# Dense graph attention: weights as the larger of two exponentials, and sums in halves of 260 columns that carry the denominator

## The diff under test

Before, VectorE makes the exponent of each pair in three operations (the sum held under a ceiling, its leaky form, less the peak), ScalarE takes one exponential, and VectorE multiplies by the counts. Now ScalarE takes two exponentials, of the logit with slope 1 and of that with slope 0.2, both less the peak, with the source's part as the bias; VectorE takes the larger, and in one operation holds it at 1 and multiplies by the counts. The features lie beside 8 columns of ones in rows of 520 (`AW`), and each pair of tiles is two products of 260 columns with the same weights; the target tiles go in groups of four, four and two, each tile in two PSUM banks, and each is copied out as it is done. The rows `s_row` and `t_row` are no longer spread at the head of `dense_attention` but during `sort_records`, by ScalarE and by six products between those of the sort. The peak row is worked out straight from PSUM.

```diff
-def sort_records(m, nc, lanes_out, src_out):
+def sort_records(m, nc, lanes_out, src_out, st, s_row, t_row):
...
+        diagonal = [m.stage[:, :, :].rearrange("p s d -> p (s d)")[:, 0:NP], m.rows[:, :, :].rearrange("p g d -> p (g d)")[:, 0:NP]]
+        bank_row = [m.ps[:, 1 + 3 * o:4 + 3 * o, :].rearrange("p a n -> p (a n)")[:, 0:NP] for o in range(2)]
+        diagonal_set, spread = sem("diagonal_set"), sem("spread")
+        st3 = st[:, :].rearrange("p (t k) -> p t k", k=2)
         with nc.Block() as block:
@@ -701,9 +706,28 @@
                 v.tensor_scalar(lanes_out[:, :], whole[:, NCB:2 * NCB], -1.0, None, ALU.add)
                 v.tensor_copy(src_out[:, :], whole[:, 0:NCB])
+            @block.scalar
+            def _(a):
+                for o in range(2):
+                    for t in range(T):
+                        last = a.activation(diagonal[o][:, t * P:(t + 1) * P], m.ident[:, :], ACT.Copy, scale=st3[:, t, o:o + 1])
+                    last.then_inc(diagonal_set, 1)
+                for o, row in enumerate((s_row, t_row)):
+                    a.wait_ge(spread, o + 1)
+                    a.activation(row, bank_row[o], ACT.Copy)
...
             @block.tensor
             def _(pe):
+                def spread_row(o):
+                    pe.wait_ge(diagonal_set, o + 1)
+                    for at in range(0, NP, D):
+                        end = min(at + D, NP)
+                        last = pe.matmul(bank_row[o][:, at:end], m.ones[:, :], diagonal[o][:, at:end], start=True, stop=True)
+                    last.then_inc(spread, 1)
                 for j in range(EC):
+                    if j in (EC // 3, 2 * EC // 3):
+                        spread_row(j // (EC // 3) - 1)
                     u = j % RING
...
-def dense_attention(m, nc, st, counts, slabs, slab_in):
...
+def dense_attention(m, nc, st, s_row, t_row, counts, slabs, slab_in):
...
+    TOGETHER = 4
+    HALF = AW // 2
...
+        marked = [rows[:, 0:NP], rows[:, NP:2 * NP]]
+        top_row = rows[:, 2 * NP:3 * NP]
+        plain = [m.region[:, 2 * NP:3 * NP], m.region[:, 3 * NP:4 * NP]]
+        peak_row, steep_row, flat_row = t_row, s_row, top_row
+        steep, flat = marked, plain
+        diagonal = m.stage[:, :, :].rearrange("p s d -> p (s d)")[:, 0:NP]
+        h_and_one = m.own[:, 0:T * AW].rearrange("p (t w) -> p t w", w=AW)
+        top, low, small = sb("top", [P, T]), sb("low", [P, 1]), sb("small", [P, T])
+        h_in, ones_set, diagonal_set, spread, row_set, turned = (
+            sem(n) for n in ("h_in", "ones_set", "diagonal_set", "spread", "row_set", "turned"))
+        plain_set, marked_set, topped, exponents_set = (sem(n) for n in ("plain_set", "marked_set", "topped", "exponents_set"))
+        low_set, small_set = sem("low_set"), sem("small_set")
...
         with nc.Block() as block:
             @block.sync
             def _(sp):
-                sp.dma_start(m.own[:, :].rearrange("p (t d) -> p t d", d=D),
-                             m.h_table.rearrange("(t p) d -> p t d", p=P)).then_inc(h_in, 16)
+                sp.dma_start(h_and_one[:, :, 0:D], m.h_table.rearrange("(t p) d -> p t d", p=P)).then_inc(h_in, 16)
                 for j in range(2):
                     sp.dma_start(*slabs[j]).then_inc(slab_in[j], 16)
                 for o in range(T):
                     sp.wait_ge(plain_set, o + 1)
                     sp.dma_start(m.count_table[o * P:(o + 1) * P, :], plain[o % 2]).then_inc(stored[o % 2], 16)
                 for j in range(2, R8 + 1):
-                    sp.wait_ge(rest_sum, needs(j))
+                    if needs(j) < T:
+                        sp.wait_ge(rest_sum, needs(j))
+                    else:
+                        sp.wait_ge(summed, T)
                     sp.dma_start(*slabs[j]).then_inc(slab_in[j], 16)
                 for b in range(2):
                     sp.wait_ge(stored[b], 16 * (T // 2))
+            @block.gpsimd
+            def _(pool):
+                pool.memset(h_and_one[:, :, D:AW], 1.0).then_inc(ones_set, 1)
             @block.vector
             def _(v):
                 ch = Chain(v, dve)
-                v.memset(low[:, :], -BIG)
-                def diagonals(out, column):
-                    for t in range(T):
-                        last = v.tensor_scalar(out[:, t * P:(t + 1) * P], m.ident[:, :], column(t), None, ALU.mult)
-                    last.then_inc(diag_set, 1)
-                diagonals(diag_a, lambda t: st3[:, t, 1:2])
-                diagonals(diag_b, lambda t: st3[:, t, 0:1])
-                v.wait_ge(row_set, 1)
+                v.memset(low[:, :], -BIG).then_inc(low_set, 1)
+                v.tensor_scalar(small[:, :], st3[:, :, 1], 0.2, None, ALU.mult).then_inc(small_set, 1)
                 for o in range(T):
                     v.wait_ge(marked_set, o + 1)
                     ch.link(v.tensor_tensor(marked[o % 2], marked[o % 2], t_row, op=ALU.min))
                     v.tensor_reduce(top[:, o:o + 1], marked[o % 2], AX.X, ALU.max).then_inc(topped, 1)
                 v.wait_ge(topped, T)
-                diagonals(diag_a, lambda t: top[:, t:t + 1])
-                v.wait_ge(row_set, 3)
-                ch.link(v.tensor_tensor(peak_row, s_row, top_row, op=ALU.add))
+                ch.link(v.scalar_tensor_tensor(out=top[:, :], in0=top[:, :], scalar=-BIG / 2, in1=top[:, :], op0=ALU.is_gt, op1=ALU.mult))
+                for t in range(T):
+                    last = v.tensor_scalar(diagonal[:, t * P:(t + 1) * P], m.ident[:, :], top[:, t:t + 1], None, ALU.mult)
+                last.then_inc(diagonal_set, 1)
+                v.wait_ge(spread, 1)
+                ch.link(v.tensor_tensor(peak_row, s_row, bank_row(0), op=ALU.add))
                 ch.link(v.scalar_tensor_tensor(out=peak_row, in0=peak_row, scalar=0.2, in1=peak_row, op0=ALU.mult, op1=ALU.max))
-                def ask(d):
-                    z = logit[d % 2]
-                    ch.link(v.scalar_tensor_tensor(out=z, in0=top_row, scalar=st3[:, d, 1:2], in1=s_row,
-                                                   op0=ALU.min, op1=ALU.add))
-                    ch.link(v.scalar_tensor_tensor(out=z, in0=z, scalar=0.2, in1=z, op0=ALU.mult, op1=ALU.max))
-                    v.tensor_tensor(z, z, peak_row, op=ALU.subtract).then_inc(asked, 1)
-                ask(0)
+                ch.link(v.scalar_tensor_tensor(out=flat_row, in0=s_row, scalar=0.2, in1=peak_row, op0=ALU.mult, op1=ALU.subtract))
+                v.tensor_tensor(steep_row, s_row, peak_row, op=ALU.subtract).then_inc(exponents_set, 1)
                 for d in range(T):
-                    if d + 1 < T:
-                        wait_at_least(v, weighed, d)
-                        ask(d + 1)
+                    b = d % 2
                     v.wait_ge(powered, d + 1)
-                    v.tensor_tensor(counts[:, d, :], logit[d % 2], counts[:, d, :], op=ALU.mult).then_inc(weighed, 1)
+                    ch.link(v.tensor_tensor(steep[b], steep[b], flat[b], op=ALU.max))
+                    v.scalar_tensor_tensor(out=counts[:, d, :], in0=steep[b], scalar=1.0, in1=counts[:, d, :],
+                                           op0=ALU.min, op1=ALU.mult).then_inc(weighed, 1)
             @block.scalar
             def _(a):
-                def row(n, out, b):
-                    a.wait_ge(spread, n + 1)
-                    a.activation(out, bank_row(b), ACT.Copy).then_inc(row_set, 1)
-                row(0, t_row, 0)
-                row(1, s_row, 1)
+                a.wait_ge(low_set, 1)
                 for o in range(T):
                     b = o % 2
                     a.wait_ge(turned, o + 1)
@@ -943,62 +960,51 @@
                     a.activation(marked[b], bank_row(b), ACT.Identity, scale=2 * BIG, bias=low[:, :]).then_inc(marked_set, 1)
                     wait_at_least(a, stored[b], o // 2 * 16)
                     a.activation(plain[b], bank_row(b), ACT.Copy).then_inc(plain_set, 1)
-                row(2, top_row, 0)
-                for d in range(T):
-                    a.wait_ge(asked, d + 1)
-                    a.activation(logit[d % 2], logit[d % 2], ACT.Exp).then_inc(powered, 1)
                 for b in range(2):
                     a.wait_ge(stored[b], 16 * (T // 2))
-                def leave(t, bank):
-                    a.activation(acc[:, t, 0:D], m.ps[:, bank, :], ACT.Copy).then_inc(left, 1)
-                a.wait_ge(first_sum, T)
-                for t in range(FIRST):
-                    leave(t, t)
-                a.wait_ge(rest_sum, T)
-                for t in range(FIRST, T):
-                    leave(t, t - FIRST)
-                a.activation(acc[:, :, D:AW], m.ps[:, FIRST, 0:T * H].rearrange("p (t h) -> p t h", h=H), ACT.Copy)
+                a.wait_ge(exponents_set, 1)
+                a.wait_ge(small_set, 1)
+                for d in range(T):
+                    b = d % 2
+                    wait_at_least(a, weighed, d - 1)
```

(71 more changed lines are left out.)

## The program it belongs to

```python
def _L0_gnn_ref(h, W, a, base_w, spline_w, edge_index):
    HW = h @ W
    row, col = (edge_index[0], edge_index[1])
    s = HW @ a[:OUT_F, 0]
    t = HW @ a[OUT_F:, 0]
    e = jax.nn.leaky_relu(s[row] + t[col], negative_slope=ALPHA)   # ALPHA = 0.2
    m = jax.ops.segment_max(e, row, num_segments=N_NODES)
    ex = jnp.exp(e - m[row])
    den = jax.ops.segment_sum(ex, row, num_segments=N_NODES)
    att = ex / den[row]
    agg = jax.ops.segment_sum(att[:, None] * h[col], row, num_segments=N_NODES)
    ...
```

## Baseline

| | us |
|---|---|
| time, median of 3 runs (lowest, highest) | 2844.06 (2837.74, 2846.02) |
| the profiled execution, its time | 2842.78 |
| the profiled execution, its span | 2841.1 |
| TensorE matmul busy | 2267.1 (80% of the span) |
| VectorE busy | 2062.0 (73%) |
| ScalarE busy | 1462.1 (51%) |
| `dense_attention`, from its first instruction (381.7) to its last copy (558.3) | 176.6 |

### Its profile

The page is one execution under the profiler, slowest core; times in us unless marked ns, Lnnn a source line. Parts: engine busy times, 40 slices in busy tenths (PEclk is TensorE's granted clock), DMA queues, the critical chain, the costliest instruction groups (busy, mean ns, idle before and its releaser), DMA issues. The chain is left out here.

```text
span 2841.1 us, 33104 instructions
## 1 busy us (share of the span) xinstructions
PE 2267.1 (80%) x7361; PEld 1102.2 (39%) x7362; DVE 2062.0 (73%) x4037; ACT 1462.1 (51%) x3780; POOL 1448.0 (51%) x1265
## 2 busy tenths in 40 slices
PE   1987657899996997868988962997499955699988
PEld 1744434444442443323333431332333324344445
DVE  6898878176766716985776991655599978799876
ACT  0038862188883003436653532664366635688854
POOL 0000000077772476987777996775277720477700
PEclk9989988999998998989999995999599985799999
DMA  2000040300003022338784344776112132477710
GB/s 105 19 1 1 1 159 0 104 3 3 3 3 137 12 52 59 126 119 275 207 263 103 120 149 149 216 211 164 8 43 46 46 93 83 147 206 205 199 46 26
DMA packets 128567, 278.03 MB, mean 98 GB/s; under 512 B 33762, under 2 KB 36599, under 8 KB 128443
## 3 DMA queue, kind: packets, MB, share of 16 engines
q0 software_dynamic: 62480, 150.74, 20.4%
q1 hardware_dynamic: 65962, 125.83, 12.5%
HBM read 208.77 MB, written 67.34 MB: 97 GB/s over the span
## 5 line engine op out<-in xcount | busy, mean ns | idle before, releaser
L157 POOL DMA_INDIRECT recA<-rec_blk,pos_blk x170 | 424.5, 2497 | 72.6 <-issue 41.2
L1641 PE MATMUL ps<-rows,stage 128*128 128x512 f32 x704 | 350.2, 622 | 139.4 <-DMA rows<-rel_table,ix_src 128.7
L1574 POOL DMA_INDIRECT rows<-rel_table,ix_src x352 | 344.5, 979 | 121.7 <-issue 57.9
L1623 DVE TENSOR_TENSOR region<-region,ps 128x512 f32 x352 | 241.8, 687 | 136.0 <-PE ps L1641 108.2
L1477 POOL DMA_INDIRECT rows<-xt_table,ib x208 | 202.7, 974 | 206.7 <-ACT ib L1445 142.5
L152 POOL COPY pos_blk<-posC 125x5 uint32 (+1 forms) x34 | 12.9, 379 | 554.6 <-POOLq L876 554.4
L2101 PE MATMUL ps<-region,own 128*128 128x512 f32 x640 | 287.6, 609 | 0.0
L1966 PE MATMUL ps<-region,rows 128*128 128x512 f32 x640 | 276.3, 592 | 0.0
L1641 PEld LDWEIGHTS ps<-rows,stage 128*128 128x128 f32 x704 | 121.2, 192 | 365.2 <-issue 238.2
L157 POOL DMA_INDIRECT recC<-rec_blk,pos_blk x170 | 224.5, 1320 | 72.6 <-issue 42.5
L1350 DVE TENSOR_REDUCE rows<-ps 128x8 f32<-128x1024 f32 x208 | 242.1, 1219 | 23.3 <-PE ps L1403 19.7
(11 more groups left out here) (365 smaller groups left out, 4283.5 us busy)
## 6 DMA issues: line engine op xcount, KB each, us to landing
rel_table<-region SPq DMA_DIRECT2D x20, 1024.0 KB, 4.3
rel_table<-rows SPq DMA_DIRECT2D x20, 1024.0 KB, 4.3
xt_table<-stage SPq DMA_DIRECT2D x40, 256.0 KB, 2.1
region<-xt_table SPq DMA_DIRECT2D x10, 1024.0 KB, 14.0
region<-in_w SPq DMA_DIRECT2D x9, 1024.0 KB, 22.1
region<-in_spline_wT SPq DMA_DIRECT2D x8, 1024.0 KB, 5.4
region<-in_basis SPq DMA_DIRECT2D x8, 1024.0 KB, 8.8
count_table<-region SPq DMA_DIRECT2D x10, 640.0 KB, 2.9
```

The source lines that it names most:

```text
L157: pool.indirect_dma_start(out=self.table, out_offset=bass.IndirectOffsetOnAxis(ap=m.pos_blk[:, u, j:j + 1], axis=0), in_=m.rec_blk[:, u, j ...
L1574: pool.indirect_dma_start(out=m.rows[:, c % G, :], out_offset=None, in_=table, in_offset=bass.IndirectOffsetOnAxis(ap=index[:, c:c + 1], a ...
L1623: v.tensor_tensor(acc, acc, m.ps[:, 2 * s, :], op=ALU.add).then_inc(added, 1)
L1641: pe.matmul(m.ps[:, 2 * s, :], onehot[:, c % HOT, :], m.rows[:, g, :], start=True, stop=True).then_inc(summed, 1)
```

## On the chip

Faster: a run takes 1.1% less time than it did.

| | kernel before | changed kernel |
|---|---|---|
| time, median (lowest, highest), 4 runs each | 2842.73 us (2837.74, 2846.02) | 2812.79 us (2798.60, 2816.57) |
| ratio, 95% interval | | 0.989 (0.9869 to 0.9911) |
| span of the profiled execution | 2841.1 us | 2808.9 us |

The kernel is 29.9 us faster. On another chip, with 11 runs beside 16 of the kernel before, it took 2803.55 us beside 2828.85, a ratio of 0.9923 (0.9898 to 0.9947).

A forecast was written before the change was run, and what follows sets the result against it. TensorE's nearly unbroken stream in the attention sums was taken as the bound. Savings of 21 (stream), 4 (drain), 3 (chain), 1 (head) and 1 us (tail of copies) sum to 30 us: 2814 us predicted, range 2804 to 2826.

The forecast's parts named there:

- The price of the short products: In the attention sums, the 8-column passes cost 0.22 us of the 1.08 us a pair.
- The price of a product of 260 columns: In the attention sums, a pair becomes four passes of 260 columns, 0.87 us if the weight loads stay hidden.
- The pace of the weights: First group of sums: VectorE makes a source tile in 3.0 us, TensorE needs 3.5 us, so TensorE sets the pace.
- The drain between the two passes over the target tiles: Between the two passes of the attention sums, a drain of 4 us goes away.
- the stream: TensorE's nearly unbroken run of 100 pairs in the sums: 0.21 us less a pair, 21 us in all.
- The chain from the last maximum to the first sum: Ahead of the sums, 21.6 us become about 18.7, 3 us less.
- The head: Start of the attention stage: moving two spreads takes out 9 us, counted as 1 because ScalarE's third copy waits for a store.
- The sort: Sort ahead of the stage: paced by VectorE, it should absorb the two spreads moved into it.

## Looking back

### Why the prediction was right, and which of its terms were not

The forecast was 2814 us, 30 us less, and 2812.79 was measured. The main cause is the one it named. Before, each of the 100 pairs of tiles cost TensorE 1.08 us, of which the product of 8 columns (two TensorE instructions) took 0.22; after, the denominators ride along in two products of 260 columns (four instructions), and a pair takes 0.877 us. From the first product to the last the sums went from 112.9 to 89.5 us, 23.4 us, of the 24.1 us that were gained by the end of the stage. That the total came within 2 us is luck: the terms together were forecast 6 us too large, and a later stage, which the change does not touch, made up for it. With 24 us alone the time would still have lain in the range.

- **The price of the short products: right.** Worked out at 0.22 us a pair from the distance of the weight loads, it was measured by leaving the short products out of the kernel before: 19.8 us less, loads 0.43 us apart. Their 8 columns don't explain that: at 0.43 us for 512 columns, the two instructions are worth about 0.01 us. It fits a weight load that they are too short to hide, though no run tried the load by itself. The Trainium skill ("TensorE: Matmul & The Clock Gate", LDWEIGHTS (loading the stationary operand)) puts a load of P columns at about P / 1.2 ns, an estimate of 107 ns for 128. The trace agrees: around a short product the loads start 0.11 us apart, and each of its two instructions costs 0.11 us.
- **The price of a product of 260 columns: right.** Forecast 0.87 us a pair (two products) if the weight loads stay hidden, measured 0.877. The Trainium skill ("FP8 and Floating Point Precision", TensorE Precision Notes) gives true FP32 four passes; by that 4 x 260 columns at 2.4 GHz are an estimate of 0.433 us for a product, and the trace agrees with 0.439.
- **The pace of the weights: right, and it is a condition of the gain.** The forecast held that VectorE, which makes the weights of one source tile in 3.0 us, keeps ahead of TensorE, which needs 3.5 us for a group of four target tiles. It took 2.93 us. With the new sums but the old weights, at 6.04 us a source tile, TensorE started the 16 instructions of a turn every 6.04 us, and the kernel gained 0.17% (ratio 0.9983, 0.9974 to 0.9993); with the new weights but the old sums it gained nothing (1.001, 0.9997 to 1.0023). Each half takes away a limit just under which the other half's lies: counted from the end of the count of edges to the layer behind the stage, the new sums alone gain 3.8 us, the new weights alone lose 1.2, and together they gain 25.4.
- **The drain between the two passes over the target tiles: mis-sized.** In it TensorE waits until ScalarE has copied the sums of the first pass out. It was put at 4 us, from no row; the wait itself took 1.75 us. Taken with the stream, 25 us were forecast and 23.4 measured. The stream alone accounts for 100 x (1.08 - 0.877) = 20.3, so what the wait, the slow first pairs and the rest gave is 3.1.
- **The chain from the last maximum to the first sum: mis-sized.** From 21.6 to 18.7 us was forecast, a gain of 3; 20.1 was measured, a gain of 1.5. The term left out is ScalarE's table load for the exponential, 1.28 us. Before, it ran while VectorE still made the peak; now it starts only when the exponents are there, and stands between them and the first exponential (436.93 to 438.21). The Trainium skill ("ScalarE: Activation LUTs", What ACT_TABLE_LOAD costs) has 1283 ns for the load and about 1380 ns more to drain. The trace agrees with the first, 1.28 us, but shows no drain: the exponential starts 1.30 us after the load starts.
- **The head: the reason was right, its 1 us was not there.** The forecast took the two spreads (products that copy a row to all partitions) out of the head and counted only 1 us for them, because a copy of ScalarE's waits for a store that is queued behind loads. The maxima did begin 6 us earlier, but that copy waited 9.32 us for a store queued behind 4608 KB of loads. The head, from the end of the count of edges to the last maximum, went from 40.8 to 41.3 us. With the loads issued behind the stores the first sum came 6.6 us earlier than in the changed kernel beside it, and from the end of the count of edges to the layer behind the stage 145.1 us passed instead of 151.6. The kernel took 2796.18 us instead of 2803.55; the intervals of these two overlap, so the gain is shown in the stage and not yet in the whole. The Trainium skill ("DMA: Bandwidth & Descriptors", Queues, rings and completion order) says that descriptors are consumed in ring order on each DMA engine. The trace agrees: the wait is 9.32 us with the loads ahead, and 0.66 us or none with the order turned round.
- **The sort: taken as free, it may have cost about 1 us.** The last operation of the count of edges, which follows the sort, started 1.3 us later in the changed kernel. Over the eight traces of all the kernels tried it started at 380.7 to 381.3 us in the three without the spreads in the sort, and at 381.4 to 383.4 in the five with them. The two groups all but touch, so that the spreads are the cause is likely and not shown.
- **What made up the difference.** The profiled pair differs by 32.2 us, and 24.1 of them come by the end of the stage. The other 8 us lie between two later relational stages, in code that was not changed: there the same 60 scatters of GpSimd kept the gathers waiting for 237.0 us in the kernel before and 228.6 in the changed one. The changed kernel took 218.6 us there on another chip, and with the loads moved 241.1 on one chip and 218.5 on another, so the change is not needed for such a difference. On a chip where both kernels were timed more often the changed kernel took 2803.55 us beside 2828.85, a ratio of 0.9923 (0.9898 to 0.9947), which is 22 us of 2842.73 and near the stage's 24. What makes a scatter long was not tried.

### What to carry to other kernels

A float32 product of 8 columns between wide ones cost 0.22 us here, a fifth of a pair, about what the weight loads of its two instructions take; fold such columns into a wide product with the same weights, split so that each part fits a bank. Before one engine's stream is made shorter, look how fast its input comes: here either half of the change alone was worth 0.2% or nothing, and both together 1%. When work is taken from the head of a stage, look which DMA the freed engine will run into, and in which order the queue was filled.

### What the runs showed of the hardware

Short gaps between products were followed at some times by half the clock (1.2 instead of 2.4 GHz) for some microseconds, and at others not. The windows behind the wait between the two passes of sums, of the new weights alone and of the kernel before (us; busy us and count of PE, PEld, DVE, ACT, POOL; PEclk, DMA share, GB/s):

```profile
523.50:528.00 4.50, 4.49 (x11) 2.58 (x12) 0.00 (x0) 1.92 (x4) 0.00 (x0) 0.62 0.01 4
```

```profile
523.80:528.00 4.20, 4.16 (x16) 2.49 (x17) 0.00 (x0) 1.94 (x4) 0.00 (x0) 1.00 0.02 4
```

After waits of 1.66 us (new weights alone) and 1.75 us (kernel before) the granted clock was 0.62 in the one, with pairs 2.13 us apart where 1.08 is usual, and stayed at 1.00 in the other. The kernel without the products of 8 columns shows 0.62 over the 4.5 us behind its wait, which was 1.75 us as well. With the new sums alone TensorE waited five times for 2.17 to 2.27 us. Two of these waits, of equal length:

```profile
473.52 3.77 PE L1001 MATMUL ps<-own,region 128*128 128x260 f32 x16 [2.27 <-DVE region L939]
479.56 5.33 PE L1001 MATMUL ps<-own,region 128*128 128x260 f32 x16 [2.27 <-DVE region L939]
```

Behind the first the granted clock was 1.00, behind the second 0.70; behind the five it was 0.69, 1.00, 1.00, 0.70 and 0.68. So the length of the gap does not decide it in these traces, and what does is open. The changed kernel has no such gap between its groups, and shows 1.00 from 480 us to the end of its sums. That is a second reason to keep a stream unbroken: a gap costs its length for certain, and some 1.6 us more when half the clock follows it (5.33 us for a turn instead of 3.77).
